# VectorE's sum of the exponentials of a layer's last two query blocks, taken one step sooner in a Mamba and local attention block on Trainium2

## What was changed

Up to step 6 nothing changes. At step 7 VectorE, which has just done the sums of block 6 and the maxima of block 8, also takes the sums and reciprocals of block 7, and only then the addition of the output projection (`wo`) and what follows. At step 8 it takes those of block 8 where those of block 7 stood, and at step 9 there are none. The instructions are the same in number and shape; the other engines' lists are untouched.

```diff
+SUM_AHEAD = min(FFN_IN_ATTN)          # FFN_IN_ATTN = {7: wo, 8: dev, 9: var, 11: norm}
...
                 for g in range(NWIN + 3):
                     if g == 0:
                         row_max(l, 0)
-                    if 1 <= g <= NWIN:
+                    if 1 <= g <= SUM_AHEAD:
                         row_sum(l, g - 1)
                         row_rec(l, g - 1)
                     if g == 0:
...
                             norm_piece(l, 1, k)
                     if g + 1 < NWIN:
                         row_max(l, g + 1)
+                    if SUM_AHEAD <= g < NWIN:
+                        row_sum(l, g)
+                        row_rec(l, g)
                     if g == min(LATE_INV_AT):
                         query_norms(l, 1)
```

## The program it belongs to

```python
x = x + ga * mamba(layernorm(x) * (1 + ca) + sa)     # a scan over the sequence, 64 states
h = layernorm(x) * (1 + cb) + sb
for l in range(2):                                   # DEPTH = 2
    # local attention: 8 heads of 64, windows of 64 queries, each sees its own window and the one before
    q, k, v = split(shift_token(h) @ wqkv[l])        # then l2norm, scales, rotary embedding
    sim = einsum('bhwid,bhwjd->bhwij', 8 * q, k)     # masked
    attn = softmax(sim)
    h = h + einsum('bhwij,bhwjd->bhwid', attn, v) @ wo[l]
    # feed-forward
    t = layernorm(shift_token(h)) * lg + lb
    a, g = split(t @ w1[l] + b1[l])
    h = h + (a * gelu(g)) @ w2[l] + b2[l]
x = x + gb * h
```

## Baseline

| | before |
|---|---|
| median of three runs | 509.74 us (508.82 to 519.01) |
| the profiled execution's own time | 507.01 us |
| its span on the slowest core (core 1) | 505.2 us (cores 501.3 to 505.2) |
| busy share of the span: PE, DVE, ACT, POOL | 81%, 83%, 69%, 67% |
| busy in 386 to 400 us (layer 0, steps up to 7): PE, DVE | 14.00, 12.21 of 14.00 us |
| busy in 400 to 410 us (layer 0, steps 7 to 11): PE, DVE, ACT, POOL | 8.40, 6.25, 5.60, 3.45 of 10.00 us |
| busy in 475 to 485 us (layer 1, steps 7 to 11): PE, DVE, ACT, POOL | 8.47, 6.25, 5.83, 3.68 of 10.00 us |
| granted TensorE clock in those three stretches | 0.89, 1.00, 1.00 |

### Its profile

How to read it: one execution, slowest core, us unless ns; L and a number is a source line. 1 busy time by engine, 2 the same in 40 slices (tenths; PEclk the granted TensorE clock), 3 DMA queues, 4 the chain that set the end, 5 groups by cost and what they waited for, 6 DMA issues and landing times. The chain is left out here.

```text
span 505.2 us, 7097 instructions; the slowest of 8 cores (501.3 to 505.2 us)
## 1 busy us (share of the span) xinstructions
PE 408.8 (81%) x2128; PEld 251.7 (50%) x2128; DVE 419.3 (83%) x823; ACT 347.5 (69%) x598; POOL 340.2 (67%) x204
## 2 busy tenths in 40 slices
PE   8897367777777777777777777788998988998985
PEld 5644344444444444444444444456556876556763
DVE  1748999999999999999999999945677856677843
ACT  2159378888888888888888888942565832535831
POOL 2330499999999999999999999942542324342310
PEclk9899569999999999999999999997997999997999
DMA  8601574443634646535335434003330000030000
GB/s 216 197 0 26 185 152 123 150 125 124 147 126 123 150 126 133 139 126 146 125 125 148 127 124 125 2 0 124 106 84 1 2 1 1 1 85 0 3 0 23
DMA packets 17032, 46.96 MB, mean 93 GB/s; under 512 B 2402, under 2 KB 5140, under 8 KB 16740
## 3 DMA queue, kind: packets, MB, share of 16 engines
q1 hardware_dynamic: 16532, 46.11, 32.2%
q0 software_dynamic: 176, 0.33, 0.4%
q10 hardware_dynamic: 288, 0.08, 0.1%
HBM read 44.11 MB, written 0.57 MB: 88 GB/s over the span
## 5 line engine op out<-in xcount | busy, mean ns | idle before, releaser
L1442 POOL TENSOR_TENSOR arena<-arena 128x1712 f32<-128x1712 f32 x63 | 244.1, 3875 | 0.0
L1183 DVE TENSOR_TENSOR_SCAN arena<-ps,arena 128x580 f32<-128x580 f32 x128 | 181.4, 1417 | 0.1
L866 ACT ACTIVATE ps<-arena 128x1024 f32<-128x1024 f32 x128 | 143.3, 1119 | 38.1 <-DVE arena L1183 32.8
L567 PE MATMUL ps<-ident,arena 128*128 128x128 f32 x512 | 83.5, 286 | 66.2 <-DVE arena L1183 50.2
L574 PE MATMUL ps<-arena,ident 128*128 128x512 f32 x256 | 132.0, 598 | 0.5 <-ACT arena L876 0.5
L567 PEld LDWEIGHTS ps<-ident,arena 128*128 128x128 f32 x512 | 54.9, 143 | 129.8 <-DVE arena L1183 102.9
L876 ACT ACTIVATE arena<-ps,arena 128x256 f32<-128x256 f32 x256 | 105.0, 460 | 1.2 <-PE ps L567 1.1
L1174 DVE SCALAR_TENSOR_TENSOR arena<-ps,arena 128x444 f32<-128x444 f32 x128 | 76.8, 600 | 0.6 <-issue 0.4
L1500 POOL TENSOR_TENSOR arena<-arena 128x512 f32<-128x512 f32 x18 | 18.7, 1041 | 39.4 <-DVE arena L1309 39.4
L1165 DVE TENSOR_TENSOR arena<-ps,arena 128x168 f32<-128x168 f32 x128 | 41.9, 329 | 0.1
L574 PEld LDWEIGHTS ps<-arena,ident 128*128 128x128 f32 x256 | 39.2, 193 | 1.2 <-ACT arena L876 1.2
(11 more groups left out here) (197 smaller groups left out, 573.4 us busy)
## 6 DMA issues: line engine op xcount, KB each, us to landing
arena<-b_rows SPq DMA_DIRECT2D x64, 512.0 KB, 4.2
arena<-c_rows SPq DMA_DIRECT2D x8, 272.0 KB, 6.9
arena<-arena SPq DMA_DIRECT2D x4, 512.0 KB, 5.6
first_weights<-in_k_tables SPq DMA_DIRECT2D x1, 1280.0 KB
arena<-in_k_tables SPq DMA_DIRECT2D x1, 1280.0 KB
first_weights<-in_ffn_wqkv SPq DMA_DIRECT2D x1, 768.0 KB
arena<-in_ffn_wqkv SPq DMA_DIRECT2D x1, 768.0 KB
xT<-in_x SPq DMA_DIRECT2D x2, 256.0 KB, 5.0
```

Source lines behind the costliest of these rows:

```text
L567: mm = pe.transpose(bank[:, b * DI + m * P:b * DI + (m + 1) * P], hst[G % STATES][:, m, tokens], ident[:])
L866: act.activation(decay(m), steps[:, m, :], ACT.Exp, scale=A[:, m, G:G + 1]).then_inc(s["da_ok"], 1)
L1183: dve.tensor_tensor_scan(hst[G % STATES][:, m, :], decay(m)[:, WARM:], dBu[G % 3][:, m, WARM:], start[:, G % 2, m:m + 1], ALU.mult, ALU.ad ...
L1442: pool.tensor_tensor(dBu[G % 3][:, :, EARLY:], du[:, :, EARLY:], row, ALU.mult).then_inc(s["dbp_ok"], 1)
```

## Forecast, written ahead of the run

The prediction took a chain of short waits, not one full engine, to set the end. Two layers times 1.19, or 2.4 us, less at most 0.2 for the late addition, gave 507.4 us, range 505.6 to 509.3.

## Timing with the edit

The kernel needs nearly the same time, 0.31% less.

With the change the kernel took 507.01 us, the median of 22 runs, where the kernel before took 508.9 us in 22 runs beside it. The ratio is 0.9969, with a 95% interval of 0.9957 to 0.998: a gain of 0.31%, or 1.6 us (1.0 to 2.2). The ratio compares fast executions alone, so it is not the quotient of the two medians, which would be 0.9963. The profiled execution took 506.73 us, with a span of 505.0 us on its slowest core, core 0.

The account below looks back on a forecast made before the run.

Parts of the forecast that it names:

- VectorE's idle time takes the sums: Step 7: block 7's sums and reciprocal, 0.98 us with hand-over, set at 475.9 fill VectorE's idle 0.96 us before the addition.
- the allowance of 0.1 us a layer for a late addition: Step 7, output projection's addition on VectorE: late by 0.1 us at most, so at most 0.2 off the summed gain.
- TensorE no longer waits for block 7: TensorE's transposition: block 7's probabilities, ready near 477.9, no longer hold it at 479.3; block 8's, near 480.4, are just in time.
- The whole 1.19 us goes: TensorE's wait for block 7 vanishes entirely in each layer: first feed-forward matmuls at 483.9, not 485.07, everything behind as much sooner.
- The other side: Rival at step 7: addition 0.98 us late per layer, next wait swallows the gain; about 511.7 us, no separate chance given.

## Review

### Why the prediction was right, and where its sum was too large

The prediction gave 507.4 us and a gain of half a per cent, by twice 1.19 us; measured were 507.01 us, with 508.9 before in the same runs, and a gain of 0.31% (0.20 to 0.43). The kernel is faster because TensorE no longer stands idle for 1.19 us in each layer, and with that its first feed-forward matmul comes 0.76 us sooner. The direction and the mechanism were right, and one term of the sum, 1.19 us a layer, measured 0.76. That 507.4 lies within 0.4 us of the measured time is in part luck, as the base below shows.

**VectorE's idle time takes the sums: right.** It was said that the sums and the reciprocal of block 7, 0.98 us with the hand-over to GpSimd, fit into the 0.96 us for which VectorE waited for the output projection. The addition starts 0.85 to 0.97 us after the last product of block 8's maxima with and without the change, in both layers of all eight cores, and the allowance of 0.1 us a layer for a late addition was not needed. With the sums put behind the addition and its copies, a place outside the idle time, the first feed-forward matmul came sooner by 0.45 us a layer in place of 0.76.

**TensorE no longer waits for block 7: right, and it needed the second half.** It was said that TensorE's wait of 1.19 us for block 7's probabilities (the softmax weights of the block, which it transposes) goes, and that block 8's, one step sooner too, are just in time. The wait is gone, and block 8's probabilities are done 0.46 us ahead of their transposition. With block 7's sums alone moved, TensorE stood idle for 1.10 us for block 8, and the kernel took 509.23 us against 509.07; with block 8's alone, the 1.19 us wait stayed, and so did the first feed-forward matmul (time ratio 0.9986, 0.9963 to 1.001). The two together are the main cause of the measured gain: the first feed-forward matmul comes 0.76 us sooner in each of two layers, 1.52 us, against 1.6 us timed.

**"The whole 1.19 us goes": too large.** This is the term that was mis-sized; it measured 0.76 us. I priced only what the moved sums do to VectorE and left out what they start: they bring GpSimd's 1.04 us multiplication forward by 2.58 us, to where it runs beside VectorE's addition and the first of the two shifted copies behind it. That copy grew from 0.29 to 0.66 or 0.77 us, and the layer norm's centring matmul and the weighing behind it on TensorE each came 0.37 us later, where I had them stay in place. That GpSimd is the reason was shown from both sides. A useless GpSimd multiplication beside the copies, in the kernel before and in its own order, stretched the same copy to 1.07 us. With the change in, and the first copy replaced by an addition that reads PSUM, the new operation took 0.41 us beside GpSimd's work and 0.2 to 0.3 us came back per layer. The transposition of block 7 kept a gain of 0.88 us (1.19 less 0.37, and some 0.07, as the transposition now starts that much ahead of the end of the matmuls before it). Another 0.12 us went before block 8's: TensorE's variance weights now load 0.11 us behind the end of VectorE's copy of the deviations, which used to end 1.25 us ahead of them. No run isolated this last part.

The Trainium skill, page "SBUF — State Buffer", section "Who interferes with whom", says that VectorE and GpSimd share one pair of SBUF ports, held exclusively for a whole instruction, that a VectorE copy in its two-port mode takes it, and that a two-input operation with both inputs in SBUF collides with GpSimd's reads. This case agrees: the copy (0.66 to 1.07 us for 0.29) and, with that copy written as a maximum of two SBUF inputs, the maximum (0.78 to 0.91) were held until GpSimd's end, and additions with one SBUF input and one in PSUM (0.41 and 0.42) were not.

**The base.** The prediction subtracted from 509.74 us, the median of three runs; over 22 runs the kernel before took 508.9. This hid the shortfall: 0.8 us of base against 0.8 us of gain (2.4 less 1.6).

**The other side**, an addition late by 0.98 us with the next wait swallowing the gain, did not come: the addition was not late. The next wait did swallow the gain where block 7's sums alone were moved.

### What to carry to other kernels

Put work into an engine's idle time in its own list only after asking which engine it releases, and what that engine's work will then stand beside: here a third of the gain went to a copy that had run alone. Where one engine's list takes two results in turn, ask whether it then waits for the second: here bringing the first forward paid only with the second. If VectorE must work beside GpSimd, let it read PSUM where it can (0.41 us here, where the copy took 0.66 to 0.77); a copy between SBUF tiles on the critical path is the one to move or to replace by an operation that reads PSUM.

### What the runs showed that I had not expected

The useless GpSimd multiplication added to the kernel before cost far more than the copy it held up: the first feed-forward matmul was 0.79 us late in 2 of 16 cases (two layers of eight cores) and 2.9 to 3.3 us late in the others. On the core looked at, TensorE's granted clock fell to 0.50 for some 6 us after a stretch of 1.50 us in which it was busy for 0.31 (what sets the fall off was not isolated), and the kernel lost 1.1% (0.8 to 1.4). The same two levels, 0.50 and 1.00, show in the spread between cores. In the profiled execution with the change, the way from the last product of block 8's maxima in layer 0 to the same in layer 1 took 74.53 us on core 0 and 72.50 us on core 4. The windows of core 0 (granted clock third from the end):

```profile
455.00:460.00 5.00, 3.20 (x34) 2.21 (x35) 4.80 (x12) 3.41 (x11) 1.04 (x1) 0.83 0.00 0
460.00:465.00 5.00, 4.67 (x18) 3.90 (x20) 2.80 (x8) 0.89 (x3) 1.04 (x1) 0.50 0.00 0
```

and of core 4, which kept 1.00 there:

```profile
455.00:460.00 5.00, 3.13 (x37) 2.27 (x36) 4.76 (x14) 3.13 (x9) 1.04 (x1) 1.00 0.00 0
460.00:465.00 5.00, 4.57 (x38) 3.82 (x40) 4.34 (x11) 2.82 (x8) 1.08 (x2) 1.00 0.00 0
```

This one difference, 2.0 us, is larger than the change's 1.5, and it falls on some cores and not on others. Between the two events the clock fell on seven of eight cores in the profiled execution of the kernel before and on two in that with the change; it is one execution of each, and no run shows whether the change has a part in it. A change of this size is read from distances inside the stage, which agreed to 0.13 us over 16 cases, and not from spans.
